# Attention and a mixture of experts on one core: the first iteration's row maxima in two halves, its transfers reordered, the root table loaded ahead, the fills respaced, the last output in thirds

## Chip, core and metric

The kernel runs on one core of a Trainium2 chip. The metric is the time of the core in microseconds (us), the median of several runs. The engines are TensorE (PE, its weight loads PEld), VectorE (DVE), ScalarE (ACT), GpSimd (POOL) and SyncE (SP), which issues most DMAs. Each takes its instructions strictly in the order of its own program; between engines only semaphores order the work. What an engine waits for holds up everything behind it on that engine.

## What is computed

Input x has 2 batches of 1024 tokens with 128 features. Cut to what matters:

```python
xn = layernorm(x)
# branch 1: 16 heads of 8, cosine attention (unit q and k), no mask
q, k, v = heads(xn @ Wq.T), heads(xn @ Wk.T), heads(xn @ Wv.T)
cos_out = softmax(g_scale * l2norm(q) @ l2norm(k).T) @ v
# branch 2: rmsnorm, rotary causal attention (16 query, 4 key heads), then 4 experts, top 2
h = xn + causal_softmax(rope(q2) @ rope(k2).T / sqrt(8)) @ v2 @ wo
probs = softmax(rmsnorm(h, g2) @ gate)
ffn_out = h + sum_e comb[e] * ((silu(f @ w1[e]) * (f @ w3[e])) @ w2[e])
return x + cos_out + ffn_out
```

## The kernel before

**Stages.** A first part reads x, normalises it (two roots per token, `roots_of`, L632), projects four chunks of 512 tokens and writes each query and key value as two rounded halves into `parts_cos` and `parts_rope`. Then come eight iterations (two batches, four groups of four heads). The experts follow, four chunks of four experts, and the output goes out in four DMAs (L480).

**An iteration** has 52 steps. Steps 0 to 31 are the cosine scores (two halves of the 1024 queries, eight key tiles, two pairs of heads), steps 32 to 37 the causal scores of queries 0 to 511 and steps 38 to 51 those of queries 512 to 1023. A step is two or four products on PE (`score_step`, L1335) into one of two double banks, one exponential on ACT (L726), and, some steps later, a value unit on PE (`value_unit`, L1354) that adds exponentials times values in bank 4. The score of step n needs the exponential of step n-2 to be done, since it writes the same banks. At the end of a half DVE copies the sums (`copy_sums`, L1009).

**The causal shift.** The cosine scores have a fixed shift; the causal ones need each query's row maximum. So 18 jobs ("max") a group compute all causal scores an extra time on PE (`fill_banks`, L1265, two fills of a 512-column bank each) and reduce them on DVE (`empty_max`: L891 for full tiles, L887 with the mask for those on the diagonal). `MAX_FILLS` says which query tiles a fill holds: fills 4, 5 and 6 are the ones with query tiles 0 to 3 (fill 5 has tile 5 besides). After the last job `shift_of_maxima` (three short DVE instructions, L987 to L995) makes the shift, PE transposes it (job "neg_max", L1298), DVE copies it to `neg_max_t` (L974), and SP writes it with four DMAs (L471) into two rows of `q_causal_t`. The score of step 32 waits for these DMAs (`neg_max_laid`).

**The order.** `jobs_of` gives each extra job of PE a step by hand, and DVE empties the banks in the same order: the 18 jobs of iteration 0 stand in steps 6 to 27 (`FIRST_MAX_STEPS`), while every later iteration gets ten of its jobs in the iteration before it (`EARLY_STEPS`) and eight in steps 8 to 22 (`MAX_STEPS`). Jobs "cos" and "rope" transpose the operands of the next iteration, which SP spreads over rows by 20 and by 14 DMAs (`lay_out_cos`, `lay_out_rope`, L420); "out" transposes the sums. All jobs share banks 5, 6 and 7 in turn, so a max job, which takes two of them, waits until DVE has read the first bank of the max job before it. Steps 2, 3 and 4 of iteration 0 also hold idle products (`warm_up`, L1218), as does the start of the program (23 of them).

**Scratch.** The first part's buffers lie in `probs`, so the exponentials of steps 2, 4 and 6 of iteration 0 wait for the last halves (`write_second_cos_halves`, L875, and `write_second_rope_halves`, L869, on DVE). POOL clears the second set of operands meanwhile (`clear_rows(1)`, then a cast into `q_cos_t1`, L588, and a memset of `k_cos_t1`, L590).

## Time and profile before

| | us |
|---|---|
| runs shown | 667.32, 667.39, 670.66 (median 667.39) |
| the profiled execution | 668.55 |
| its span, first to last instruction | 666.8 |
| granted clock of TensorE, mean | 0.995 of 2.4 GHz |
| busy: PE / ACT / DVE / POOL | 624.2 / 465.0 / 377.3 / 105.4 |
| first exponential of iteration 0 | 53.09 |
| iteration 0 (from first exponential to first exponential) | 68.67 |
| iteration 3 | 57.17 |

PE's busy time holds modelled ends and some waiting inside the queue, so it is no measure of how full PE is. The rows with "[0.65 <-DVE ...]" are of more use: the idle time of an engine ahead of that row, and what ended it. The trace's times start at the first instruction; the profiled execution is 1.16 us above the median of the runs shown.

### The profile page before, as it was taken

How to read it: one execution, taken by the hardware profiler on the slowest of the kernel's cores; microseconds unless marked ns; L12 is line 12 of the kernel's file. 1: busy time of each engine (PE TensorE's matmuls, PEld its weight loads, DVE VectorE, ACT ScalarE, POOL GpSimd, SP SyncE). 2: the span in 40 equal slices, each digit the busy share in tenths (PEclk: the TensorE clock that was granted, in tenths of full speed). 3: DMA queues.
4: the chain of work that ended last, by engine and by line, in shares of the span. 5: the costliest groups of instructions: out<-in, count | busy, mean ns of one | idle time of the engine just before them, and what ended most of it. 6: DMA issues, size and time to landing. Idle time of an engine off the chain costs nothing.

```text
span 666.8 us, 11655 instructions
## 1 busy us (share of the span) xinstructions
PE 624.2 (94%) x4222; PEld 289.9 (43%) x4222; DVE 377.3 (57%) x1094; ACT 465.0 (70%) x531; POOL 105.4 (16%) x257
## 2 busy tenths in 40 slices
PE   7878889999999999999999999999999899999996
PEld 6555333333333343333333333343333456565664
DVE  6897875564655556556555554655552366533433
ACT  1567768888898888889889888988988634422221
POOL 4584002102100310210021021022001310000000
PEclk9889999999999999999999999999999999999999
DMA  3002213113031220407222040221000000000000
GB/s 89 1 6 43 36 19 61 26 24 57 11 49 22 45 39 11 65 5 186 34 34 49 3 64 13 37 43 25 1 3 1 1 0 1 17 0 17 1 16 16
DMA packets 17527, 19.52 MB, mean 29 GB/s; under 512 B 6720, under 2 KB 14144, under 8 KB 17472
## 3 DMA queue, kind: packets, MB, share of 16 engines
q1 hardware_dynamic: 15072, 18.50, 15.6%
q8 instruction: 34, 0.56, 0.4%
q10 hardware_dynamic: 2400, 0.30, 0.3%
q14 instruction: 21, 0.17, 0.1%
HBM read 3.84 MB, written 1.05 MB: 7 GB/s over the span
## 4 chain that ended last, share of the span: by engine, by line
PE 77%; DVE 16%; issue 3%; ACT 2%; DMA 1%; SPq 0%; POOL 0%; DVEq 0%; ACTq 0%; POOLq 0%
PE ps L1354 28%; PE ps L1335 19%; PE ps L1440 7%; PE ps L1265 6%; PE ps L1425 5%; PE ps L1426 5%; PE ps L1302 3%; DVE neg_piece L891 3%; DVE masked_scores L887 3%; DVE out_t L1009 2%; PE ps L1288 1%; ACT probs L726 1%; PE ps L1284 1%; DVE probs L1201 1%; DVE xn L825 1%
## 5 line engine op out<-in xcount | busy, mean ns | idle before, releaser
L726 ACT ACTIVATE probs<-ps 128x1024 f32<-128x1024 f32 (+2 forms) x416 | 393.7, 991 | 73.9 <-PE ps L1335 68.3
L887 DVE CUSTOM_DVE_ANT_0 masked_scores<-ps,mask_q 128x384 bf16<-128x384 f32 (+3 forms) x256 | 111.6, 487 | 67.9 <-PE ps L1265 67.5
L1354 PE MATMUL ps<-probs,v_cos_pad 128*32 128x512 f32 x1024 | 136.4, 605 | 0.0
L1335 PE MATMUL ps<-q_cos_t,k_cos_t 64*128 64x512 f32 x512 | 121.2, 472 | 1.4 <-ACT probs L726 1.4
L601 POOL TENSOR_SCALAR_AFFINE_SELECT probs<-probs 128x512 f32<-128x512 f32 x64 | 40.5, 638 | 404.9 <-ACT probs L726 404.9
L1335 PEld LDWEIGHTS ps<-q_cos_t,k_cos_t 64*128 64x128 f32 x512 | 47.7, 184 | 116.8 <-ACT probs L726 75.1
L891 DVE TENSOR_REDUCE neg_piece<-ps 128x1 f32<-128x512 f32 x128 | 82.1, 684 | 20.0 <-PE ps L1265 20.0
L775 ACT ACTIVATE probs<-ps 128x512 f32<-128x512 f32 x48 | 28.5, 596 | 79.3 <-PE ps L1426 71.7
L1265 PE MATMUL ps<-k_causal_t,q_causal_t 33*128 33x512 f32 (+3 forms) x384 | 63.9, 370 | 18.5 <-DVE neg_piece L891 10.6
L1354 PE MATMUL ps<-probs,v_causal_pad 128*32 128x512 f32 (+3 forms) x768 | 78.5, 496 | 0.3 <-POOL probs L601 0.3
L1335 PE MATMUL ps<-q_causal_t,k_causal_t 64*128 64x512 f32 (+3 forms) x384 | 72.4, 404 | 3.9 <-ACT probs L726 2.3
L1201 DVE TENSOR_TENSOR probs<-probs,ps 128x512 f32<-128x512 f32 x48 | 32.9, 686 | 63.5 <-ACT probs L775 59.0
L1335 PEld LDWEIGHTS ps<-q_causal_t,k_causal_t 64*128 64x128 f32 x384 | 34.5, 184 | 76.9 <-issue 43.5
L1425 PE MATMUL ps<-probs,parts_cos 128*128 128x512 f32 x96 | 49.5, 598 | 0.2
L1265 PEld LDWEIGHTS ps<-k_causal_t,q_causal_t 33*128 33x128 f32 x384 | 34.9, 186 | 32.7 <-DVE neg_piece L891 18.4
L1440 PEld LDWEIGHTS ps<-parts_rope,probs 128*128 128x128 f32 x384 | 44.5, 192 | 10.6 <-DVE probs L1201 10.6
L1426 PE MATMUL ps<-probs,parts_cos 128*128 128x512 f32 x96 | 49.0, 592 | 0.0
L1440 PE MATMUL ps<-parts_rope,probs 128*128 128x128 f32 x384 | 45.9, 276 | 2.1 <-DVE probs L1201 2.0
L1009 DVE COPY out_t<-ps 128x512 f32<-128x512 f32 x32 | 22.1, 690 | 34.1 <-PE ps L1354 34.1
L1354 PEld LDWEIGHTS ps<-probs,v_cos_pad 128*32 128x32 f32 x1024 | 20.1, 108 | 34.2 <-issue 25.6
L907 DVE RECIPROCAL recip<-ps 128x16 f32<-128x16 f32 x32 | 8.2, 258 | 43.2 <-PE ps L1302 43.2
L1426 PEld LDWEIGHTS ps<-probs,parts_cos 128*128 128x128 f32 x96 | 18.2, 190 | 23.0 <-issue 23.0
(153 smaller groups left out, 468.6 us busy)
## 6 DMA issues: line engine op xcount, KB each, us to landing
q_causal_t<-parts_t_rope SPq DMA_DIRECT2D x64, 64.0 KB
q_cos_t<-parts_t_cos SPq DMA_DIRECT2D x56, 64.0 KB
k_cos_t<-parts_t_cos SPq DMA_DIRECT2D x28, 64.0 KB
k_cos_t<-parts_t_cos SPq DMA_DIRECT2D x56, 32.0 KB
...
```

Source lines behind the costliest of these rows:

```text
L601: pool.affine_select(out=triangle, in_=triangle, compare_op=ALU.is_ge, fill=0.0, base=0, pattern=[[0, GROUP], [1, P]], channel_multiplier= ...
L726: act.activation(step_probs(n), step_scores(n), ACT.Exp).then_inc(probs_ready, 1)
L887: ins = dve.tensor_tensor_reduce(out=masked_scores[:, head % 2, at:at + keys], in0=scores, in1=mask_q[:, BANK - keys:BANK], scale=-1.0, sc ...
L891: ins = dve.tensor_reduce(to, scores, AX.X, ALU.max, negate=True)
L1009: dve.tensor_copy(out_t[:, half * BANK:(half + 1) * BANK], acc).then_inc(sums_copied, 1)
L1201: dve.tensor_tensor(hidden[e % 2][:, h, :], gated[k % 2], ps[:, 2 + k % 2, :], ALU.mult)\
L1265: ins = pe.matmul(aux(m + i)[:, at - keys:at], rounded(q_causal_t[it % 2][rows, pair, t * P:(t + 1) * P]), rounded(k_causal_t[it % 2][rows ...
L1335: ins = pe.matmul(slot(n)[:, i, at:at + width], rounded(keys[:, j * P:(j + 1) * P]), rounded(queries[:, q0:q0 + width]), start=True, stop= ...
L1354: ins = pe.matmul(acc[32 * h:32 * h + 32, lo:], v, unit_probs(n)[:, h, lo:], start=j == 0, stop=True, skip_group_check=True)
L1425: pe.matmul(ps[:, k % 2, :], w_1[:, e, h * P:(h + 1) * P], tokens, start=True, stop=True)
L1426: pe.matmul(ps[:, 2 + k % 2, :], w_3[:, e, h * P:(h + 1) * P], tokens, start=True, stop=True)\
L1440: ins = pe.matmul(ps[:, 4 + e % 2, t * DIM:(t + 1) * DIM], hidden[e % 2][:, h, t * P:(t + 1) * P], w_2[:, e * HT + h, :], start=h == 0, st ...
```

## The change

In words: (1) the dummy root `load_table(2, Sqrt)` runs ahead of `roots_of(0)`. (2) POOL waits for the last halves of the first part before it clears the second set of operands. (3) The idle products of steps 3 and 4 are gone. (4) In iteration 0 the jobs of fills 4 to 6 come first, then a shift for queries 0 to 511 alone, then the other 12 jobs and a shift for queries 512 to 1023; step 32 waits for the first and step 38 for the second. Each half of the shift is written by eight DMAs of one row. Jobs "cos" of iteration 1 come ahead of jobs "rope", and SP's order follows: cos, first half's shift, rope, second half's shift. The early jobs of iteration 1 stand in steps 37 to 50. (5) In the other iterations the jobs that stood in neighbouring steps are moved apart. (6) The last expert's output products go by thirds of the hidden units, each of the four token tiles in a bank of its own, and the last output goes out in two DMAs.

```diff
-EARLY_STEPS = (30, 32, 34, 35, 41, 42, 46, 48, 49, 51)
-MAX_STEPS = (8, 10, 12, 14, 16, 18, 19, 22)
-FIRST_MAX_STEPS = (6, 7, 8, 10, 11, 13, 14, 16, 17, 18, 19, 20, 21, 22, 23, 25, 26, 27)
+EARLY_STEPS = (30, 32, 34, 36, 38, 40, 42, 44, 47, 49)
+MAX_STEPS = (8, 10, 12, 14, 16, 18, 20, 22)
+FIRST_MAX_JOBS = (tuple(n for n, (pair, fill) in enumerate(MAX_JOBS) if fill in (4, 5, 6)),
+                  tuple(n for n, (pair, fill) in enumerate(MAX_JOBS) if fill not in (4, 5, 6)))
+FIRST_MAX_STEPS = ((6, 8, 9, 11, 13, 14), (16, 17, 19, 21, 22, 24, 25, 27, 28, 30, 31, 33))
+FIRST_EARLY_STEPS = (37, 39, 40, 42, 43, 44, 46, 47, 49, 50)
+HALF_1_STEP = COS_STEPS + 6
...
     if it == 0:
-        out += [(step, 0, ("max", 0, n)) for n, step in enumerate(FIRST_MAX_STEPS)]
-        out += [(24, 0, ("out", 0, 0)), (29, 0, ("neg_max", 0, 0)), (12, 0, ("rope", 1, 0)), (15, 0, ("rope", 1, 1))]
-        out += [(step, 0, ("cos", 1, n)) for n, step in enumerate((28, 30))]
+        for half in range(2):
+            out += [(step, 0, ("max", 0, n)) for n, step in zip(FIRST_MAX_JOBS[half], FIRST_MAX_STEPS[half])]
+        out += [(17, 0, ("neg_max", 0, 0)), (35, 0, ("neg_max", 0, 1)), (24, 0, ("out", 0, 0))]
+        out += [(7, 0, ("cos", 1, 0)), (10, 0, ("cos", 1, 1)), (20, 0, ("rope", 1, 0)), (23, 0, ("rope", 1, 1))]
...
+            def lay_out_first_shifts(half):
+                sp.wait_ge(aux_read, fills_through("neg_max", 0, half))
+                for h in range(GROUP):
+                    for s in range(HALVES):
+                        row = (h % 2) * HEAD_ROWS + SHIFT_ROW + s
+                        first = 2 * SEQ_TILES * h + SEQ_TILES * s + CT * half
+                        sp.dma_start(q_causal_t[0][row:row + 1, h // 2, half * BANK:(half + 1) * BANK],
+                                     neg_max_t[first:first + CT, :]).then_inc(neg_max_laid, 16)
...
+                if it == 0:
+                    lay_out_cos(1)
+                    lay_out_first_shifts(0)
+                    lay_out_rope(1)
+                    lay_out_first_shifts(1)
+                    continue
...
+            pool.wait_ge(cos_halves, CHUNKS)
+            pool.wait_ge(rope_halves, CHUNKS)
             clear_rows(1)
...
             act.wait_ge(constants_made, 4)
+            load_table(2, ACT.Sqrt)
             roots_of(0)
...
                 if n == 2:
                     pe.wait_ge(other_rows_copied, 4)
-                if 2 <= n <= 4:
                     warm_up(WARM_UP, 5)
                 if n % STEPS == COS_STEPS:
-                    pe.wait_ge(neg_max_laid, (it + 1) * LAID["neg_max"])
+                    pe.wait_ge(neg_max_laid, neg_max_through(shifts_of(it) if it else 1))
+                if n == HALF_1_STEP:
+                    pe.wait_ge(neg_max_laid, neg_max_through(2))
...
+            def last_down():
+                c, e = CHUNKS - 1, EXPERTS - 1
+                pe.wait_ge(experts_done["outputs_summed"], c * EXPERTS + (e + 1))
+                for h in range(HT):
+                    pe.wait_ge(experts_done["hidden"], c * (EXPERTS * HT) + (e * HT + max(h, 1) + 3))
+                    for t in range(CT):
+                        ins = pe.matmul(ps[:, last_banks[t], t * DIM:(t + 1) * DIM],
+                                        hidden[e % 2][:, h, t * P:(t + 1) * P], w_2[:, e * HT + h, :],
+                                        start=h == 0, stop=h == HT - 1, skip_group_check=True)
+                        if h == HT - 1:
+                            ins.then_inc(experts_done["last_tiles"], 1)
```

First place, PE in iteration 0 around the shift that the score of step 32 waits for, before: L1298 transposes the shift, L1265 with `k_causal_t1` is an early job of iteration 1, L1335 with `q_causal_t0` of 512 columns is step 32 and then 33.

```order
L1298 MATMUL ps<-ident,neg_max_parts 128x128
L1354 MATMUL ps<-probs,v_cos_pad 32x512 x4
L1335 MATMUL ps<-q_cos_t0,k_cos_t0 128x512 x2
L1284 MATMUL ps<-ident,parts_cos 128x128 x4
L1265 MATMUL ps<-k_causal_t1,q_causal_t1 128x512 x2
L1335 MATMUL ps<-q_cos_t0,k_cos_t0 128x512 x2
L1354 MATMUL ps<-probs,v_cos_pad 32x512 x4
L1335 MATMUL ps<-q_causal_t0,k_causal_t0 128x512 x2
```

The same engine in the changed kernel, around its second transpose of a shift (L1360); L1398 with 128x256 is step 36, with 128x128 step 37, and with 128x512 step 38, which waits for the second half; L1327 is a max job, L1417 a value unit.

```order
L1398 MATMUL ps<-q_causal_t0,k_causal_t0 128x384 x4
L1360 MATMUL ps<-ident,neg_max_parts 128x128
L1398 MATMUL ps<-q_causal_t0,k_causal_t0 128x256 x4
L1417 MATMUL ps<-probs,v_causal_pad0 32x512 x4
L1398 MATMUL ps<-q_causal_t0,k_causal_t0 128x128 x4
L1364 MATMUL ps<-ident,out_t 128x128 x4
L1327 MATMUL ps<-k_causal_t1,q_causal_t1 128x512 x2
L1398 MATMUL ps<-q_causal_t0,k_causal_t0 128x512 x2
L1417 MATMUL ps<-probs,v_causal_pad0 32x384 x4
```

What moved: between a shift's transpose and the score that waits for it stood two value units, two scores and two jobs; in the changed kernel one value unit, two short scores and two jobs.

Second place, SP in iteration 0, before: the last rope rows of iteration 1, the shift (L471), the first of the 20 cos transfers.

```order
L420 DMA k_causal_t1<-parts_t_rope 16x1024
L420 DMA k_causal_t1<-parts_t_rope 8x1024 x2
L420 DMA q_causal_t1<-parts_t_rope 16x1024 x8
L471 DMA q_causal_t0<-neg_max_t 2x8x128 x4
L420 DMA k_cos_t1<-parts_t_cos 16x1024
```

The same engine in the changed kernel, from the last cos transfers of iteration 1 on; L487 is `lay_out_first_shifts`.

```order
L442 DMA q_cos_t1<-parts_t_cos 16x1024 x2
L487 DMA q_causal_t0<-neg_max_t 1x4x128 x8
L442 DMA k_causal_t1<-parts_t_rope 16x1024
L442 DMA k_causal_t1<-parts_t_rope 8x1024 x2
L442 DMA q_causal_t1<-parts_t_rope 16x1024 x8
L487 DMA q_causal_t0<-neg_max_t 1x4x128 x8
```

What moved: cos stands ahead of rope, and one group of four transfers for the shift has become two groups of eight, the second behind the rope rows.

## Rows read from the trace of the kernel before

**Rows 1.** Busy time by stretch: us, then each engine's busy us and count, clock.

```profile
53.09:121.76 68.67, 60.76 (x448) 25.38 (x450) 49.51 (x127) 50.64 (x55) 11.29 (x26) 1.00 0.22 35
236.36:293.53 57.17, 55.09 (x421) 21.15 (x417) 32.37 (x101) 49.24 (x54) 7.87 (x25) 1.00 0.21 34
```

**Rows 2.** Timeline of the start: start us, us, engine, line, names, count, [idle before].

```profile
2.30 8.09 PEld L1218 LDWEIGHTS ps<-ident 128*128 128x128 f32 x46 [2.30 <-POOL mask_q L492]
...
7.42 1.28 ACT L632 ACT_TABLE_LOAD   x1 [7.42 <-DVE roots L815]
...
12.85 2.96 PE L1236 MATMUL ps<-w_qk,probs 128*128 128x416 f32 x8
...
28.70 4.76 PE L1236 MATMUL ps<-w_qk,probs 128*128 128x416 f32 x8 [2.10 <-DVE probs L836]
```

**Rows 3.** Busy time by stretch, as in the first group, two stretches at half clock.

```profile
28.85:32.26 3.41, 3.41 (x6) 1.63 (x7) 3.41 (x3) 1.09 (x3) 3.41 (x3) 0.50 0.00 0
...
45.92:49.32 3.40, 3.40 (x12) 2.31 (x9) 2.65 (x4) 1.85 (x4) 3.36 (x7) 0.50 0.10 16
```

**Rows 4.** Timeline, steps 0 to 6 of iteration 0: DVE, POOL and ACT.

```profile
53.49 2.60 POOL L588 CAST q_cos_t<-rest_of_q 128x2048 fp32r<-128x2048 f32 x1
...
54.26 2.91 DVE L875 TENSOR_TENSOR parts_cos<-probs,parts_cos 128x1024 fp32r<-128x1024 f32 x1
...
57.21 1.03 ACT L726 ACTIVATE probs<-ps 128x1024 f32<-128x1024 f32 x1 [2.20 <-DVE parts_cos L875]
...
59.21 1.23 DVE L875 TENSOR_TENSOR parts_cos<-probs,parts_cos 128x1024 fp32r<-128x1024 f32 x1 [1.30 <-ACT parts_cos L672]
```

**Rows 5.** Waits of PE, 62.7 to 100.5 (steps 6 to 32): total us, times, longest.

```profile
PE ps L1265 <- DVE neg_piece L887: 3.1, 4, 1.0
PE ps L1265 <- DVE neg_piece L891: 1.5, 3, 0.6
```

**Rows 6.** Timeline of the shift in iteration 0; last line is the chain that ended last.

```profile
95.49 0.28 DVE L974 COPY neg_max_t<-ps 64x128 f32<-64x128 f32 x1
95.80 2.69 SPq L471 DMA_DIRECT2D q_causal_t<-neg_max_t  x4
...
98.17 1.28 DVE L891 TENSOR_REDUCE neg_piece<-ps 128x1 f32<-128x512 f32 x2
...
100.48 1.94 ACT L726 ACTIVATE probs<-ps 128x1024 f32<-128x1024 f32 x2 [1.29 <-PE ps L1335]
...
97.88 1.95 DMA q_causal_t<-neg_max_t
```

**Rows 7.** Timeline of PE in iteration 3, steps 19 to 21.

```profile
256.69 0.50 PE L1265 MATMUL ps<-k_causal_t,q_causal_t 33*128 33x512 f32 x2 [0.65 <-DVE neg_piece L887]
257.02 0.40 PE L1335 MATMUL ps<-q_cos_t,k_cos_t 64*128 64x512 f32 x2
257.36 1.07 PE L1354 MATMUL ps<-probs,v_cos_pad 128*32 128x512 f32 x8
258.35 0.49 PE L1335 MATMUL ps<-q_cos_t,k_cos_t 64*128 64x512 f32 x2
```

**Rows 8.** Timeline of ACT there, steps 17 to 20.

```profile
254.47 4.08 ACT L726 ACTIVATE probs<-ps 128x1024 f32<-128x1024 f32 x4
```

**Rows 9.** Waits of PE in iteration 3 (236.4 to 293.5).

```profile
PE ps L1265 <- DVE neg_piece L891: 1.3, 3, 0.6
PE ps L1265 <- DVE neg_piece L887: 0.6, 1, 0.6
```

**Rows 10.** Timeline of the end: the last expert's sums, products and output.

```profile
659.86 1.12 DVE L1189 SCALAR_TENSOR_TENSOR x_tok<-ps,comb,x_tok 128x128 f32<-128x128 f32 x4
...
659.99 2.94 PE L1440 MATMUL ps<-parts_rope,probs 128*128 128x128 f32 x24 [1.41 <-DVE probs L1201]
662.98 1.13 DVE L1189 SCALAR_TENSOR_TENSOR x_tok<-ps,comb,x_tok 128x128 f32<-128x128 f32 x4 [2.00 <-PE ps L1440]
664.13 0.37 SPq L480 DMA_DIRECT2D out_dram<-x_tok  x1
```

More of the change, by code:

```diff
@@ L142, in jobs_of @@
     if more:
-        out += [(step, 0, ("max", it + 1, n)) for n, step in enumerate(EARLY_STEPS)]
+        out += [(step, 0, ("max", it + 1, n)) for n, step in enumerate(EARLY_STEPS if it else FIRST_EARLY_STEPS)]
     return sorted(out, key=lambda x: x[:2])
@@ L199, in fills_through, with shifts_of, neg_max_through @@
     return FIRST_FILL[n] + (2 if job[0] == "max" else 1)
+def shifts_of(it):
+    return it + 2
 WEIGHT_STEPS = 21
-LAID = {"cos": 16 * 5 * GROUP, "rope": 16 * (2 * GROUP + 6), "neg_max": 16 * GROUP}
+LAID = {"cos": 16 * 5 * GROUP, "rope": 16 * (2 * GROUP + 6), "neg_max": 16 * GROUP, "first_neg_max": 16 * 2 * GROUP}
+def neg_max_through(shifts):
+    return min(shifts, 2) * LAID["first_neg_max"] + max(shifts - 2, 0) * LAID["neg_max"]
 def build(nc, x, wq_cos, wk_cos, wv_cos, g_scale, g1, g2, wq, wk, wv, wo, gate, w1, w2, w3,
@@ L474, in _ @@
                     lay_out_cos(it + 1)
-            for c in range(CHUNKS):
+            for c in range(CHUNKS - 1):
                 b, t0 = divmod(c * CT, SEQ_TILES)
@@ L481, in _ @@
                   .then_inc(experts_done["stored"], 16)
-            sp.wait_ge(experts_done["stored"], 16 * CHUNKS)
+            for t in range(TILES - CT, TILES, 2):
+                b, t0 = divmod(t, SEQ_TILES)
+                dst = out[b, t0 * P:(t0 + 2) * P, :].rearrange("(t p) d -> p t d", p=P)
+                sp.wait_ge(experts_done["last_tiles_summed"], t + 2 - (TILES - CT))
+                sp.dma_start(dst, x_tok[:, t * DIM:(t + 2) * DIM].rearrange("p (t d) -> p t d", t=2))\
+                  .then_inc(experts_done["stored"], 16)
+            sp.wait_ge(experts_done["stored"], 16 * (CHUNKS + 1))
         @block.gpsimd
@@ L978, in empty_banks, with shift_of_maxima @@
                         empty_max(m + i, it, 2 * pair + i, fill)
-                    if a == len(MAX_JOBS) - 1:
-                        shift_of_maxima(m + 2, it)
+                    if it == 0 and a in (FIRST_MAX_JOBS[0][-1], FIRST_MAX_JOBS[1][-1]):
+                        half = a == FIRST_MAX_JOBS[1][-1]
+                        shift_of_maxima(m + 2, half + 0, slice(half * CT, (half + 1) * CT))
+                    elif a == len(MAX_JOBS) - 1:
+                        shift_of_maxima(m + 2, it + 1, slice(0, SEQ_TILES))
                 else:
                     normalise(m, it, a)
-            def shift_of_maxima(read, it):
+            def shift_of_maxima(read, shifts, tiles):
                 dve.wait_ge(aux_read, read)
-                dve.tensor_tensor(neg_max[:, :, :], neg_piece[:, :, :, 0], neg_piece[:, :, :, 1],
+                dve.tensor_tensor(neg_max[:, :, tiles], neg_piece[:, :, tiles, 0], neg_piece[:, :, tiles, 1],
                                   ALU.min).then_inc(neg_max_steps, 1)
                 halves = neg_max_parts[:, 0:2 * GROUP * SEQ_TILES].rearrange("p (h s t) -> p s h t", h=GROUP, s=HALVES)
-                dve.wait_ge(neg_max_steps, it * 3 + 1)
-                if it:
-                    dve.wait_ge(aux_filled, fills_through("neg_max", it - 1, 0))
-                dve.tensor_copy(rounded(halves[:, 0]), neg_max[:, :, :]).then_inc(neg_max_steps, 1)
-                dve.wait_ge(neg_max_steps, it * 3 + 2)
-                dve.tensor_tensor(rounded(halves[:, 1]), neg_max[:, :, :], halves[:, 0], ALU.subtract)\
-                   .then_inc(neg_max_steps, 1)
+                dve.wait_ge(neg_max_steps, shifts * 3 + 1)
+                if shifts:
+                    dve.wait_ge(aux_filled, fills_through("neg_max", max(shifts - 2, 0), 1 if shifts == 2 else 0))
+                dve.tensor_copy(rounded(halves[:, 0, :, tiles]), neg_max[:, :, tiles]).then_inc(neg_max_steps, 1)
+                dve.wait_ge(neg_max_steps, shifts * 3 + 2)
+                dve.tensor_tensor(rounded(halves[:, 1, :, tiles]), neg_max[:, :, tiles], halves[:, 0, :, tiles],
+                                  ALU.subtract).then_inc(neg_max_steps, 1)
             def copy_sums(n):
@@ L1180, in add_expert @@
             def add_expert(c, e):
-                dve.wait_ge(experts_done["down_products"], c * EXPERTS + (e + 3))
+                last = (c, e) == (CHUNKS - 1, EXPERTS - 1)
+                if not last:
+                    dve.wait_ge(experts_done["down_products"], c * EXPERTS + (e + 3))
                 if e == 0:
@@ L1188, in add_expert @@
                     at = (c * CT + t) * EXPERTS + e
+                    if last:
+                        dve.wait_ge(experts_done["last_tiles"], t + 1)
+                    bank = last_banks[t] if last else 4 + e % 2
                     ins = dve.scalar_tensor_tensor(
-                        out=acc_t, in0=ps[:, 4 + e % 2, t * DIM:(t + 1) * DIM], scalar=comb[:, at:at + 1], in1=acc_t,
+                        out=acc_t, in0=ps[:, bank, t * DIM:(t + 1) * DIM], scalar=comb[:, at:at + 1], in1=acc_t,
                         op0=ALU.mult, op1=ALU.add)
-                ins.then_inc(experts_done["outputs_summed"], 1)
+                    if last:
+                        ins.then_inc(experts_done["last_tiles_summed"], 1)
+                if not last:
+                    ins.then_inc(experts_done["outputs_summed"], 1)
             for c in range(CHUNKS):
```

22 lines of the change are left out of this document (13 added, 9 removed).

## Prediction

> **What bounds the kernel now.** I read the stretches first. Iteration 3 takes 57.17 us and iteration 0 takes 68.67 [rows 1], so 11.5 us lie in the first iteration alone, and iterations 1 to 7 look like iteration 3. Inside an iteration PE and ACT set the pace by turns: two cosine steps on PE are two scores and a value unit, and a score follows a max job after 0.33 us, a value unit follows a score after 0.34, the next score follows the unit after 0.99 [rows 7]; with a job among them that is some 1.9 us. ACT starts its exponentials 0.92 apart when nothing holds it (two in 1.94, one lasting 1.02) [rows 6], so it needs 1.84. A job on PE thus costs little where ACT leads and up to 0.35 where PE leads. DVE sits behind both: a max job takes it 1.28 [rows 6], and PE waits where two jobs follow each other too closely [rows 5, 9].
>
> **Part by part.** The sum is made against the profiled execution.
>
> *A, the root table: -1.3.* The load of 1.28 us stands ahead of the first roots on ACT [rows 2]; ahead of it ACT only issues DMAs, so in its new place the load is hidden by the statistics that DVE still makes. Of the 1.28 PE can't use all: its 23 idle products, which are unchanged, last until 10.39 (2.30 + 8.09) [rows 2], and the first transposes already follow them at once. What moves up is the first projection, from 12.85 to about 11.75, since it need no longer wait behind the second chunk's transposes: -1.1. The rest of the first part hangs on that projection and moves with it; a little more is won where it meets the second stretch at half clock (45.92 to 49.32) [rows 3] later in its queue: -0.2. Bounds -1.0 and -1.9.
>
> *B, POOL's wait: -1.6.* The first long L875 takes 2.91 us while POOL's cast runs beside it, the second, alone, 1.23 [rows 4]. The exponential of step 2 waits for the first one. With POOL held back this gives 1.68, less a little. POOL's clearing then runs beside reductions out of PSUM and ends, by my count, before DVE has the cos rows ready for SP. The idle products of steps 3 and 4 are free to go, as PE waits there anyway; the price if their cover is gone is a drop of the clock, since PE then idles some 2.0 us between steps 4 and 5, about the 2.10 that stand ahead of the half-clock stretch from 28.85 on [rows 2, 3]. I do not charge it; it would cost 1. Bounds -0.6 and -1.7.
>
> *C, steps 6 to 32: -4.1.* PE waits 3.1 + 1.5 us for DVE's reductions there, and ACT 1.29 for the score of step 32, which waits for the shift [rows 5, 6]: 5.9 in all. The 18 jobs now have 28 steps in place of 22, and step 32 needs only the first half's rows, which SP has written long before (20 cos transfers and eight of the shift end some 7 us earlier). Jobs that still follow too closely stand at steps 8/9, 16/17 (with the transpose of the shift behind), 24/25 and 30/31; at 0.4, 0.65, 0.5 and 0.2 they leave 1.8. DVE then has about 29 us of work in 34. Bounds -2.5 and -5.0.
>
> *D, the second half's shift: +4.9.* This wait is new. Behind the last job (step 33) DVE reduces, makes the shift, and, by the order of its program, copies the sums before it copies the transposed shift. Then SP issues eight transfers in place of four. Four take 2.69 us, 0.67 each, and the last one has landed 1.95 after its start [rows 6]: from the copy's end to the last landing 7 x 0.67 + 1.95 = 6.65 us, plus 0.03 until SP starts. From the transpose on, PE has only the transpose itself, step 36, one unit, step 37, an "out" and one max job: 0.35 + 0.35 + 1.0 + 0.3 + 0.6 + 0.3 = 2.9 us. The copy ends 0.9 after the transpose begins, so the rows are there 7.6 us after it, and PE stands for 4.7; everything behind step 38 on PE stands with it, and ACT and DVE run dry. Refilling costs 0.2 more. Eight smaller transfers have no row: the shortest issue of another transfer from SBUF is 0.37 [rows 10], which gives 7 x 0.41 + 1.95 = 4.8 and a wait of 2.9; at 0.74 an issue the wait is 5.2. I take 0.67, the same tile, queue and pair of memories. Bounds +3.1 and +5.4.
>
> The Trainium skill (DMA: Bandwidth & Descriptors, "Rules for kernel authors") speaks against this edit: many small transfers should be made one large one, as below 64 KB one pays mostly overhead, and these hold 2 KB each. By bytes alone the eight would cost no more than the four they replace (half the bytes), and D would be about +2.1; by the rule they cost twice as much. No row here shows the smaller form.
>
> *E, crowding behind step 38: +2.5.* Nine early jobs stand there now, six before. Three more at 0.35 are 1.05. They stand in runs (39/40, 42/43/44, 46/47, 49/50), where the follower waits until DVE has read a bank; such a follower costs up to 0.65 [rows 7, 9]. Before there were two runs. I count 0.6, 0.7, 0.7 and 0.1 for the four, less 0.65 for the old two: +1.45. Bounds +1.0 and +3.5.
>
> *F, the clock: +0.9.* PE idles 4.7 us in D. An idle time of 2.10 stands ahead of a stretch of 3.4 us at 1.2 GHz, where a projection took 4.76 in place of 2.96 [rows 2, 3]. The same stretch behind step 38 would cost PE up to 1.7, of which waits for ACT hide about half. Bounds 0 and +1.7.
>
> *G, the respaced jobs of iterations 1 to 7: -3.2.* PE waits 1.3 + 0.6 = 1.9 us an iteration for reductions [rows 9], but not all of it is there to win. In steps 17 to 20 ACT works without a pause (four exponentials in 4.08) [rows 8]; the second of them, step 18's, ends near 256.5, and step 20's score can't be written before. So of the wait of 0.65 [rows 7], which begins at 256.04, some 0.45 would be a wait for ACT instead: 0.2 is won. Going through steps 34 to 51 in the same way I find the wait at 35 turned into one for step 34's exponential (0.1 to 0.2 won) and those at 42 and 49 traded against jobs that delay units at 38 and 40 and a wait for step 48's exponential; the next iteration's step 2 comes out 0.3 earlier. That is 0.5 an iteration for six iterations and 0.2 for the last, which has no early jobs. Bounds -1.0 and -5.5.
>
> *H, the end: -2.0.* PE stands 1.41 us for the last hidden third, then needs 2.94, then DVE 1.13 [rows 10]. By thirds the first two (16 of 24 passes) fit into that standing time and the start of the DVE's previous sums. The last third begins at about 660.2 and its first tile is there at 660.7; DVE is free at 660.98 (659.86 + 1.12) and ends at 662.1 in place of 664.11. The output starts by two, the second DMA as much later than the sum as now; each holds half the bytes. Bounds -1.6 and -2.3.
>
> Sum: -1.3 - 1.6 - 4.1 + 4.9 + 2.5 + 0.9 - 3.2 - 2.0 = **-3.9**. The profiled execution's 668.55 would become 664.65; it lies 1.16 above the median, so the median goes from 667.39 to **663.5**.
>
> **Rivals.** *1, the second half arrives in time.* If the small transfers are issued in about 0.4 us and the runs of E hide behind the wait they follow, D + E + F is near +2.5 in place of +8.3, and the time 657.7. For it: the shortest issues; against it: every transfer of this tile took 0.6 to 0.7. *2, the respacing wins nothing.* ACT's double bank is what PE meets next in all three places, G is -0.5 and the time 666.2. For it: only 0.2 of 0.65 could be found in the place I followed in full; against it: in steps 48 to 51 PE leads. *3, the clock stays low (slower than before).* After 4.7 us of idling PE runs in short bursts between waits for ACT; if half clock lasts to the end of iteration 0, some 17 us at half rate cost about 7.5 in place of 0.9, and the time is 670.1, or 671 and more if step 5 starts low too. [...] For it: the runs of E; against it: neither low stretch of the trace is longer than 3.4 us [rows 3]. *4, the halves don't do what they say:* SP's list (20 + 8 + 14 transfers at 0.64 to 0.67) ends about 3 us before the second shift is ready; if it ran later the wait of D would grow one for one.
>
> **Chances.** Forecast 0.55, rival 1 0.22, rival 2 0.13, rival 3 0.07, rival 4 0.03. Faster or slower by over 0.5% means 3.3 us, about what can be told from no change: below 664.05, above 670.7. The forecast lies only 0.55 under that line, so its own terms put it on either side: 0.53 of its chance below. With rival 1 that makes 0.52 faster; slower is most of rival 3 and some of 4, 0.06; the rest, 0.42, is the same. The range reaches to rival 1's neighbourhood and over rival 2: 658.5 to 667.0.
>
> **What would show it.** A: the first projection near 11.75. B: L875 near 1.23 and step 6's exponential 1.6 us nearer to step 0's. C: step 32's exponential 41.5 to 42.5 us after step 0's in place of 47.4 (100.48 less 53.09) [rows 1, 6]. D: one long wait of PE for `neg_max_t`'s DMAs ahead of step 38, 4 to 5 us, with eight issues of 0.6 to 0.7 ahead of it; a wait under 3 means rival 1. E and F: from step 38 to the next iteration 3 to 4 us more than now, with a half-clock stretch in it. G: iterations 1 to 6 near 56.7; 57.1 means rival 2. H: DVE's last sum 2.0 earlier against the last projection. The forecast is wrong in its core if iteration 0 is more than 2 us shorter than now; I expect 70 to 72 in place of 68.7.

## The result and the profile after

The changed kernel takes 674.18 us (median; 671.37 to 678.76) against 667.4 for the kernel before on the same chips: a ratio of 1.0068, 95% interval 1.0047 to 1.0089. It is slower; 663.5 was forecast. (The quotient of the two medians is larger, 1.010, since nine of the 17 runs of the kernel before lie at 667.3 to 667.4 and the other eight 1 to 9 us above.) Single runs lie the higher the lower TensorE's mean granted clock was in them (671.4 at 0.985 to 0.987, 678.8 at 0.972), so every ratio below is against runs of the kernel before on the same chip.

The profiled execution took 675.7, its span is 673.97 against 666.82. The same stages of both traces, busy time by stretch (us, then each engine's busy us and count, TensorE's granted clock, DMA share, GB/s): up to the first exponential, from there to step 6's, to step 32's, to step 38's, to the next iteration's first, and from the last exponential to the end. Before:

```profile
0.00:53.09 53.09, 42.29 (x220) 32.89 (x221) 43.39 (x101) 24.57 (x38) 34.33 (x67) 0.94 0.16 35
53.09:62.79 9.70, 8.34 (x63) 5.08 (x61) 6.75 (x5) 7.26 (x9) 4.75 (x3) 1.00 0.31 51
62.79:100.48 37.69, 32.38 (x231) 12.38 (x227) 29.91 (x93) 25.50 (x26) 0.00 (x0) 1.00 0.15 25
100.48:106.49 6.01, 5.66 (x46) 2.35 (x46) 4.90 (x9) 4.98 (x7) 3.22 (x17) 1.00 0.55 85
106.49:121.76 15.27, 14.39 (x120) 5.56 (x116) 7.96 (x21) 12.91 (x14) 3.31 (x7) 1.00 0.20 32
...
522.17:666.82 144.65, 136.60 (x656) 83.89 (x651) 66.43 (x186) 45.28 (x77) 6.77 (x6) 1.00 0.03 8
```

And after, where the fourth and fifth rows show the loss, and the clock 0.71 beside it:

```profile
0.00:54.26 54.26, 41.05 (x220) 31.68 (x221) 43.79 (x102) 24.87 (x39) 32.21 (x65) 0.94 0.17 34
54.26:61.99 7.73, 5.32 (x38) 2.31 (x39) 4.81 (x5) 7.25 (x9) 1.49 (x1) 1.00 0.39 64
61.99:96.35 34.36, 31.17 (x225) 12.02 (x223) 27.45 (x87) 25.27 (x26) 4.79 (x4) 1.00 0.31 49
96.35:107.59 11.24, 6.18 (x45) 2.49 (x45) 4.85 (x13) 4.97 (x6) 4.60 (x20) 0.85 0.13 22
107.59:130.72 23.13, 21.39 (x130) 7.66 (x126) 13.09 (x33) 12.98 (x15) 1.90 (x3) 0.71 0.00 1
...
530.40:673.97 143.57, 137.81 (x656) 85.38 (x651) 66.54 (x186) 45.35 (x77) 6.76 (x6) 0.99 0.03 8
```

By stage: +1.17, -1.97, -3.33, +5.23, +7.86, then -0.72 for iterations 1 to 7 (400.41 to 399.69 in all) and -1.08 at the end; the sum is the +7.15 of the spans. Steps 0 to 32 won nearly what was forecast (5.3 of 5.7); steps 38 to 51 lost far more, and the first part lost where it should have won.

In steps 0 to 32, timeline of DVE and of ACT (answers to [rows 4] and to ACT's row in [rows 6]), and then PE's waits for DVE (answer to [rows 5]):

```profile
55.16 1.22 DVE L924 TENSOR_TENSOR parts_cos<-probs,parts_cos 128x1024 fp32r<-128x1024 f32 x1
...
96.35 3.35 ACT L775 ACTIVATE probs<-ps 128x1024 f32<-128x1024 f32 x4 [1.27 <-PE ps L1398]
```

```profile
PE ps L1327 <- DVE neg_piece L936: 1.5, 2, 0.7
PE ps L1327 <- DVE neg_piece L940: 0.9, 2, 0.5
```

The last halves' instruction takes 1.22 in place of 2.91. PE waits 2.4 for DVE in place of 4.6. But ACT still stands 1.27 ahead of step 32's exponential (1.29 before): its score no longer waits for the shift, but stands behind a max job that waited 0.74 for DVE.

The other answer to [rows 6] is the shift of the second half, timeline of the changed kernel (start us, us, engine, line, names, count, [idle before]):

```profile
100.10 5.39 SPq L487 DMA_DIRECT2D q_causal_t<-neg_max_t  x8
...
106.69 0.79 PE L1398 MATMUL ps<-q_causal_t,k_causal_t 64*128 64x512 f32 x2 [4.20 <-DMA q_causal_t<-neg_max_t]
...
116.18 1.94 PE L1417 MATMUL ps<-probs,v_causal_pad 128*32 128x512 f32 x8
...
121.54 1.07 PE L1417 MATMUL ps<-probs,v_causal_pad 128*32 128x512 f32 x8
```

Eight issues at 0.67, PE stands 4.20 us ahead of step 38, and behind it a value unit takes 1.94 in place of 1.07. The stretches at 1.2 GHz, answer to [rows 3], by stretch:

```profile
11.98:15.38 3.40, 3.40 (x8) 1.84 (x7) 2.84 (x18) 0.81 (x2) 0.00 (x0) 0.50 0.01 2
...
104.14:121.19 17.05, 13.87 (x66) 4.64 (x66) 7.13 (x11) 6.92 (x7) 0.00 (x0) 0.50 0.01 2
534.22:537.62 3.40, 3.40 (x16) 3.05 (x15) 1.14 (x1) 1.13 (x2) 0.59 (x1) 0.50 0.00 0
```

A fourth, from 46.11 to 49.52, has its counterpart in [rows 3]. The long one fills most of steps 38 to 51; the first lies on the first projection, the last on the start of the experts. The timeline of the start answers [rows 2]:

```profile
2.29 6.56 PEld L1280 LDWEIGHTS ps<-ident 128*128 128x128 f32 x46 [2.29 <-POOL mask_q L537]
...
4.68 1.28 ACT L678 ACT_TABLE_LOAD   x1 [4.68 <-issue]
...
11.57 0.77 PE L1288 MATMUL ps<-ident,xn 128*128 128x128 f32 x4 [1.29 <-DVE xn L874]
...
12.13 4.58 PE L1298 MATMUL ps<-w_qk,probs 128*128 128x416 f32 x8
...
19.86 2.97 PE L1298 MATMUL ps<-w_qk,probs 128*128 128x416 f32 x8
...
29.42 3.06 PE L1298 MATMUL ps<-w_qk,probs 128*128 128x416 f32 x8 [2.10 <-DVE probs L885]
```

The table is loaded ahead, and the first projection begins at 12.13 (12.85 before, [rows 2]), but takes 4.58 where the next takes 2.97. The idle products end at 8.85, not at 10.39: the granted clock rose at 5.15 here and at 8.37 in the trace before, on the same instructions. The Trainium skill (TensorE: Matmul & The Clock Gate, "What's actually happening") says that the moment of this rise varies from run to run, by half a microsecond either way. The two traces agree that it varies, but the 3.22 us between them are more than that figure allows. The third projection stands 2.10 us, as in [rows 2], and yet runs at 2.4 GHz (3.06, in place of 4.76): the same idle time brought a stretch in one trace and none in the other.

For iteration 3, the waits of PE (us in all, times, longest), answer to [rows 9], and one place on its timeline, answer to [rows 7, 8]:

```profile
PE ps L1398 <- ACT probs L775: 2.1, 5, 0.5
```

```profile
262.12 4.81 ACT L775 ACTIVATE probs<-ps 128x1024 f32<-128x1024 f32 x5 [0.18 <-PE ps L1398]
...
265.15 0.50 PE L1398 MATMUL ps<-q_cos_t,k_cos_t 64*128 64x512 f32 x2 [0.54 <-ACT probs L775]
```

The 1.9 us of waits for DVE are gone to the last, and 2.1 us of waits for ACT stand in their place. The end, answer to [rows 10]:

```profile
668.01 2.86 PE L1516 MATMUL ps<-parts_rope,probs 128*128 128x128 f32 x24
...
669.45 2.28 DVE L1248 SCALAR_TENSOR_TENSOR x_tok<-ps,comb,x_tok 128x128 f32<-128x128 f32 x8
671.24 0.89 SPq L525 DMA_DIRECT2D out_dram<-x_tok  x2
```

DVE's last sums follow the ones before without a gap, where they waited 2.00.

### The profile page after: what moved, and what is told of

Same layout as the page of the kernel before. It is cut to its first block, busy times and chain, and to the rows that moved or that the text cites. A ratio compares the mean times of both kernels' runs of the same rounds, so it can differ in the third digit from the quotient of the medians.

```text
span 674.0 us, 11630 instructions
## 1 busy us (share of the span) xinstructions
PE 627.0 (93%) x4199; PEld 289.5 (43%) x4199; DVE 377.6 (56%) x1098; ACT 463.6 (69%) x532; POOL 104.5 (16%) x257
## 4 chain that ended last, share of the span: by engine, by line
PE 76%; ACT 10%; DVE 9%; issue 3%; DMA 1%; SPq 1%; POOL 0%; ACTq 0%; DVEq 0%; POOLq 0%
PE ps L1417 27%; PE ps L1398 20%; ACT probs L775 9%; PE ps L1503 6%; PE ps L1488 5%; PE ps L1489 5%; PE ps L1327 4%; PE ps L1364 2%; PE ps L1350 1%; PE ps L1346 1%; DVE probs L1263 1%; DVE xn L874 1%; PE ps L1298 1%; SPq L487 1%; DVE parts_cos L924 1%
## 5 line engine op out<-in xcount | busy, mean ns | idle before, releaser
L1417 PE MATMUL ps<-probs,v_cos_pad 128*32 128x512 f32 x1024 | 136.4, 605 | 0.0
L1398 PE MATMUL ps<-q_cos_t,k_cos_t 64*128 64x512 f32 x512 | 122.4, 478 | 7.4 <-ACT probs L775 7.1
L1398 PEld LDWEIGHTS ps<-q_cos_t,k_cos_t 64*128 64x128 f32 x512 | 47.6, 183 | 126.5 <-ACT probs L775 89.1
L1398 PE MATMUL ps<-q_causal_t,k_causal_t 64*128 64x512 f32 (+3 forms) x384 | 74.1, 424 | 16.6 <-ACT probs L775 12.4
L1417 PE MATMUL ps<-probs,v_causal_pad 128*32 128x512 f32 (+3 forms) x768 | 81.6, 513 | 0.3 <-POOL probs L649 0.3
L1398 PEld LDWEIGHTS ps<-q_causal_t,k_causal_t 64*128 64x128 f32 x384 | 33.5, 188 | 96.4 <-ACT probs L775 63.1
L1327 PE MATMUL ps<-k_causal_t,q_causal_t 33*128 33x512 f32 (+3 forms) x384 | 61.5, 357 | 3.4 <-DVE neg_piece L940 1.9
L1503 PEld LDWEIGHTS ps<-parts_rope,probs 128*128 128x128 f32 x360 | 41.7, 192 | 8.3 <-DVE probs L1263 8.3
L1503 PE MATMUL ps<-parts_rope,probs 128*128 128x128 f32 x360 | 42.9, 276 | 0.7 <-DVE probs L1263 0.6
L1327 PEld LDWEIGHTS ps<-k_causal_t,q_causal_t 33*128 33x128 f32 x384 | 36.8, 190 | 8.6 <-DVE neg_piece L940 3.9
L1417 PEld LDWEIGHTS ps<-probs,v_cos_pad 128*32 128x32 f32 x1024 | 20.1, 108 | 34.0 <-issue 27.8
L1417 PEld LDWEIGHTS ps<-probs,v_causal_pad 128*32 128x32 f32 x768 | 17.0, 110 | 25.0 <-issue 14.8
```

The source lines that it names most:

```text
L1327: ins = pe.matmul(aux(m + i)[:, at - keys:at], rounded(q_causal_t[it % 2][rows, pair, t * P:(t + 1) * P]), rounded(k_causal_t[it % 2][rows ...
L1398: ins = pe.matmul(slot(n)[:, i, at:at + width], rounded(keys[:, j * P:(j + 1) * P]), rounded(queries[:, q0:q0 + width]), start=True, stop= ...
L1417: ins = pe.matmul(acc[32 * h:32 * h + 32, lo:], v, unit_probs(n)[:, h, lo:], start=j == 0, stop=True, skip_group_check=True)
L1503: ins = pe.matmul(ps[:, 4 + e % 2, t * DIM:(t + 1) * DIM], hidden[e % 2][:, h, t * P:(t + 1) * P], w_2[:, e * HT + h, :], start=h == 0, st ...
```

## The experiments

The theory after the result: PE's 4.2 us of standing ahead of step 38 bring the long stretch at 1.2 GHz, and that stretch is what the forecast missed. The rival: the nine early jobs and PE's turns with ACT cost the 7.9 us at any clock.

| run | edit | ratio to before, 95% interval |
|---|---|---|
| e1 | changed, 30 idle products ahead of step 38 | 1.0022 (0.9997 to 1.0047) |
| e5 | changed, 18 idle products there | 0.9998 (0.9977 to 1.0019) |
| e13 / e14 / e15 | changed, 4 / 9 / 13 there | 1.0051 (1.0025 to 1.0077) / 1.0016 (0.9991 to 1.0042) / 0.9994 (0.9969 to 1.0019) |
| e2 | changed, four transfers a half | 0.9941 (0.9916 to 0.9965) |
| e3 | changed, halves undone | 0.9916 (0.9884 to 0.9948) |
| e4 | changed, 32 idle products at the start | 1.0053 (1.0029 to 1.0077) |
| e7 | before, root table ahead | 0.9970 (0.9943 to 0.9997) |
| e8 / e9 | before, POOL's wait without / with idle products of steps 3, 4 | 1.0004 (0.9983 to 1.0025) / 0.9996 (0.9969 to 1.0023) |
| e6 | halves, four transfers, second half's jobs earlier | 0.9908 (0.9875 to 0.9941) |
| e10 / e12 | e6 and products ahead of step 5 / and more in the first part | 0.9901 (0.9869 to 0.9933) / 0.9905 (0.9872 to 0.9938) |
| e11 | e3 and products ahead of step 5 | 0.9957 (0.9933 to 0.9981) |

**Is it the clock? (e1, e5)** The wait stays; PE multiplies the identity meanwhile, into the banks that step 38 will write.

```diff
+                if n == HALF_1_STEP:
+                    warm_up(30, SLOTS[SLOT[n]][0])
+                    pe.wait_ge(neg_max_laid, neg_max_through(2))
```

> The changed kernel with 30 idle products on PE, in the banks that step 38 will write, ahead of its wait for the second half's rows; the wait itself stays. Theory (clock): PE's idle 4.2 us there bring the stretch at 1.2 GHz from 104.13 to 121.20, and it is this that makes the time from step 38's exponential to the next iteration's first 23.13 us in place of 15.27. With PE kept at work the stretch goes, that time is about 17.5 (15.3 and the 2.5 forecast for the crowding), and the median comes to 668 to 669.5. Rival (crowding): nine early jobs and PE's turns with ACT cost the 7.9 at either clock; that time stays at 22 to 23 and the median at 673 to 674.

With 30 the products took 6.96 us and ended well after the rows were there, so the stage ahead of step 38 grew to 13.58; behind it, without a stretch at 1.2 GHz, step 38 to the next iteration took 17.88. The median, 672.0, lies above the expected one, but on that chip the kernel before itself took 670.57. So the same with 18:

> As the run with 30 idle products ahead of step 38, with 18: the 30 took 6.96 us, 0.23 each, and ended 2.7 us after the rows were there. Theory (clock): 18 take 4.2 us, the length of the wait; the time from step 32's exponential to step 38's falls from 13.58 to 11.2 to 11.5, that from step 38's to the next iteration's first stays at 17.9 with no stretch at 1.2 GHz behind it, and the time against the kernel before is 0.3% shorter than with 30, about 0.999 of it. Rival: products that stop short of the rows leave PE standing long enough for the clock to fall after all; then the second number is 22 to 23 and the ratio 1.005.

Timeline of PE there, and then the last stage by stretch:

```profile
102.14 4.29 PE L1280 MATMUL ps<-ident 128*128 128x128 f32 x36
106.36 0.50 PE L1399 MATMUL ps<-q_causal_t,k_causal_t 64*128 64x512 f32 x2
```

```profile
106.97:124.86 17.89, 15.59 (x130) 6.11 (x122) 12.87 (x33) 12.89 (x15) 1.90 (x3) 1.00 0.00 1
```

Step 38's exponential comes 10.91 after step 32's, hardly earlier than in the changed kernel (11.24), yet what follows takes 17.89 in place of 23.13, at a clock of 1.00. Of the 7.86 us, 5.24 go with the clock; the 2.6 left at full clock are the crowding, with the refill behind the wait, which no run tells apart. The rival, that all 7.9 come at any clock, falls; the loss against the kernel before is gone (0.9998).

**How long must PE stand? (e13, e14, e15)** The same edit with 4, 9 and 13 products.

> The changed kernel with 4 idle products ahead of step 38's wait, some 0.9 us, so that PE stands about 3.3 us in place of 4.2; all else, the crowding behind it too, is as in the changed kernel. Theory (length of the idle time): 3.3 us still bring a long stretch at 1.2 GHz, 10 to 17 us, and step 38 to the next iteration stays at 21 to 23. Rival (bursts): it is PE's work in bursts behind step 38 that keeps the clock low, so any stretch that begins there lasts to the end of the crowded steps, whatever the idle time: 17 us in all three of these runs.

> The same with 9 products, 2.1 us, so that PE stands about 2.1. Theory: as in the run with four transfers, where PE stood 2.3 us, one stretch of 3.41 us, and 18.5 to 19.5 from step 38 to the next iteration; against the kernel before 1.000 to 1.002. Rival (bursts): 10 us or more at 1.2 GHz and 21 to 23, 1.005.

> The same with 13 products, 3.0 us, so that PE stands about 1.2. Theory: no stretch behind step 38, or one of 3.41 us at most; 17.9 to 19 to the next iteration, 0.999 to 1.001 of the kernel before. Rival (bursts): if a stretch begins at all it lasts 10 us or more, 21 to 23.

Step 38's score in the three, one row each:

```profile
105.74 0.79 PE L1399 MATMUL ps<-q_causal_t,k_causal_t 64*128 64x512 f32 x2 [3.06 <-DMA q_causal_t<-neg_max_t]
```

```profile
105.96 0.49 PE L1399 MATMUL ps<-q_causal_t,k_causal_t 64*128 64x512 f32 x2 [1.98 <-DMA q_causal_t<-neg_max_t]
```

```profile
107.16 0.49 PE L1399 MATMUL ps<-q_causal_t,k_causal_t 64*128 64x512 f32 x2 [1.06 <-DMA q_causal_t<-neg_max_t]
```

The stretch at 1.2 GHz behind it, by stretch, for the first two (the third has none there):

```profile
105.44:119.08 13.64, 12.72 (x60) 4.50 (x64) 6.58 (x11) 6.93 (x7) 0.00 (x0) 0.50 0.00 1
```

```profile
107.21:117.44 10.23, 9.61 (x50) 3.75 (x46) 5.84 (x9) 5.47 (x7) 0.00 (x0) 0.50 0.01 2
```

So 4.20, 3.06, 1.98 and 1.06 us of standing stand ahead of 17, 13.6, 10.2 and 0 us at 1.2 GHz, and step 38 to the next iteration takes 23.1, 22.6, 21.5 and 17.9. The longer PE stood, the longer the stretch, as the theory had it; but for 1.98 us it gave 3.41 (it took e2's standing for 2.3 us, where the row below has 1.46), and the long ones all end 9.5 to 10.6 us before the next iteration, near the end of the crowded steps, as the bursts of the rival would have it. Nor does the idle time settle the length: e4 (below) leaves this wait as it is in the changed kernel, and its trace has 4.17 us of standing and 13.65 at 1.2 GHz, in place of 4.20 and 17.07. Its row of step 38's score, and its stretch:

```profile
107.37 0.79 PE L1398 MATMUL ps<-q_causal_t,k_causal_t 64*128 64x512 f32 x2 [4.17 <-DMA q_causal_t<-neg_max_t]
```

```profile
107.36:121.01 13.65, 13.02 (x64) 4.50 (x64) 6.89 (x11) 6.92 (x7) 0.00 (x0) 0.50 0.00 1
```

At about 2 us it is open whether a stretch comes at all: ahead of step 5 PE stands 1.80 to 1.99 us in eleven traces (the changed kernel's and e1 to e6, e8, e13 to e15), and a stretch at 1.2 GHz follows in six of them (e4, e5, e8, e13 to e15), none in five. The mean granted clock over all runs of each kernel keeps the order: 0.982 for the changed kernel, then 0.986, 0.9895 and 0.992 for e13 to e15, and 0.992 for e5, where PE doesn't stand. e14's trace is from one of the lowest of its ten runs (0.985; 0.985 to 0.995), so its 10.2 us are long for that kernel. What ends such a stretch stays open.

**Eight issues or four? (e2)** The shift's columns are ordered so that a head's eight rows of a half are neighbours.

```diff
-                    for s in range(HALVES):
-                        row = (h % 2) * HEAD_ROWS + SHIFT_ROW + s
-                        first = 2 * SEQ_TILES * h + SEQ_TILES * s + CT * half
-                        sp.dma_start(q_causal_t[0][row:row + 1, h // 2, half * BANK:(half + 1) * BANK],
-                                     neg_max_t[first:first + CT, :]).then_inc(neg_max_laid, 16)
+                    row = (h % 2) * HEAD_ROWS + SHIFT_ROW
+                    first = 2 * SEQ_TILES * h + 2 * CT * half
+                    sp.dma_start(q_causal_t[0][row:row + 2, h // 2, half * BANK:(half + 1) * BANK],
+                                 neg_max_t[first:first + 2 * CT, :]).then_inc(neg_max_laid, 16)
...
```

> The changed kernel with each half of the first shift in four transfers of two rows in place of eight of one row (the columns of the transposed shift are set in another order, so that a head's eight rows of a half are neighbours). Theory: an issue costs 0.67 whatever it holds, so the issues take 2.7 in place of 5.39 and PE's wait ahead of step 38 is 1.5 in place of 4.2. If the clock then stays at 2.4 GHz, the time from step 38's exponential to the next iteration is about 17.5 and the median 666 to 667.5; if 1.5 us of idling still bring the long stretch at 1.2 GHz, the wait alone is won and the median is 671 to 672. Rival (by bytes): the larger transfers take as much longer as they hold more, the wait stays at 4 and the median at 674.

```profile
98.57 2.69 SPq L486 DMA_DIRECT2D q_causal_t<-neg_max_t  x4
...
102.43 0.70 PE L1401 MATMUL ps<-q_causal_t,k_causal_t 64*128 64x512 f32 x2 [1.46 <-DMA q_causal_t<-neg_max_t]
```

```profile
102.57:105.97 3.40, 3.40 (x16) 1.08 (x16) 0.22 (x1) 1.66 (x2) 0.00 (x0) 0.50 0.00 0
```

An issue costs 0.67 with 4 KB as with 2 KB, and as with the 8 KB of the kernel before ([rows 6]); by bytes the eight would have taken no longer than these four. The rule that the prediction held against the edit (the Trainium skill, DMA: Bandwidth & Descriptors, "Rules for kernel authors") is borne out: 2.69 against 5.39. PE stands 1.46, one stretch of 3.41 follows, and step 38 to the next iteration takes 19.04. The ratio is 0.9941: this edit alone turns the loss into a gain.

**Without the halves (e3).** The kernel before with the four other parts: root table, POOL's wait, respacing, last output.

```diff
-        for half in range(2):
-            out += [(step, 0, ("max", 0, n)) for n, step in zip(FIRST_MAX_JOBS[half], FIRST_MAX_STEPS[half])]
+        out += [(step, 0, ("max", 0, n)) for n, step in enumerate(FIRST_MAX_STEPS)]
...
```

> The changed kernel with the halves of iteration 0 undone: its 18 jobs, its one shift, the order of SP and the early jobs' table as in the kernel before but for the respaced table; the root table, POOL's wait, the idle products, the respacing and the last output by thirds stay. Theory: all of the loss lies in the halves, and what stays is worth what the two traces show (first exponentials 2.0 nearer, respacing 0.7, end 1.0, the first part 0 to 1.1): median 663 to 664. Rival (the first part): the 1.17 us by which the changed kernel's first exponential came later belong to the root table's place, and then the median is 665 or more, with the first exponential at 54 again.

Median 664.7 on a chip where the kernel before took 670.57. Its trace has the first exponential at 51.67, 7.89 to step 6, 66.87 for iteration 0, 399.82 for the others and 142.22 for the end. All of the loss came with the halves as the changed kernel lays them out; the rival on the first part falls.

**The halves without the wait (e6).** Four transfers, the second half's jobs up by one or two steps, and its transpose from step 35 to 33.

```diff
-FIRST_MAX_STEPS = (..., (16, 17, 19, 21, 22, 24, 25, 27, 28, 30, 31, 33))
-FIRST_EARLY_STEPS = (37, 39, 40, 42, 43, 44, 46, 47, 49, 50)
+FIRST_MAX_STEPS = (..., (16, 17, 19, 20, 22, 23, 25, 26, 27, 28, 30, 31))
+FIRST_EARLY_STEPS = (35, 37, 39, 41, 42, 44, 45, 47, 49, 50)
```

> The halves kept, with four transfers a half, the second half's twelve jobs moved up by one or two steps (16, 17, 19, 20, 22, 23, 25, 26, 27, 28, 30, 31), its transpose from step 35 to 33, and the next iteration's early jobs spread over steps 35 to 50. Theory: the rows land before step 38's score is due, PE does not stand, the clock stays at 2.4 GHz; 42.5 to 43 us from the first exponential to step 32's, 6.1 to 6.8 on to step 38's, 17 to 17.5 on to the next iteration, so 66 to 67 for iteration 0, the same as without halves (66.87) and 0.989 to 0.993 of the kernel before. Rival: the jobs, closer again, make PE wait for reductions as in the kernel before, the first number is 44 or more and iteration 0 over 68.

The stages ahead of and behind step 38's exponential:

```profile
95.14:101.70 6.56, 5.43 (x45) 2.39 (x47) 3.45 (x10) 5.03 (x6) 3.14 (x17) 1.00 0.01 3
101.70:117.71 16.01, 15.14 (x128) 5.81 (x120) 12.77 (x33) 12.73 (x15) 3.36 (x8) 1.00 0.00 1
```

No wait, no stretch, and with the early jobs spread the last stage is 0.7 longer than in the kernel before, in place of 2.6. To step 32 it takes 43.46, half a microsecond more than expected; iteration 0 takes 66.02. At 0.9908 it beats both kernels, but not e3 (0.9916) by anything that can be told.

**The first part and the lead (e7, e4).** First e7, on the kernel before, then e4, on the changed one.

```diff
             act.wait_ge(constants_made, 4)
+            load_table(2, ACT.Sqrt)
             roots_of(0)
```

```diff
-EARLY_WARM_UP, BETWEEN_CHUNKS, WARM_UP = 23, 8, 6
+EARLY_WARM_UP, BETWEEN_CHUNKS, WARM_UP = 32, 8, 6
```

> The kernel before with the root table's load moved ahead of the statistics, and nothing else. Theory: the first part is 0.7 to 1.1 us shorter wherever the clock is the same (in the two traces the first projection began at 12.13 and 12.85), so 0.9985 of the time before. Rival (clock): the earlier first transposes leave PE standing sooner and bring a stretch at 1.2 GHz into the first projection in some runs, which costs 1.6 there: 0.9995 to 1.001.

> The changed kernel with 32 idle products at the start in place of 23. Theory: in the profiled run the idle products ended at 9.04, PE stood for 0.59 and 1.29 us around the first transposes, and the first projection ran at 1.2 GHz (4.58 us in place of 2.96); nine more products cover that time, the projection takes 2.96, the first exponential is at 52 to 52.7 and the median 671.5 to 673. Rival: the stretch at 1.2 GHz comes from the waits behind the transposes whatever stands ahead of them; then the first exponential stays at 54 or the products hold the transposes up, and the median stays at 674 or rises by up to 1.

In e7's trace the first exponential stands at 51.66 in place of 53.09, with stretches at 1.2 GHz at 28.2 and 45.2, as in [rows 3] (28.85, 45.92): the load's place is worth 1.43 where the clock is the same, and the time went down by 0.3%. e4 missed: its idle products end at 12.40 in place of 8.85 and hold the transposes up, as its rival had it, so that the first projection runs at 2.4 GHz but begins at 13.76 in place of 12.13. The first exponential comes at 53.28, its trace has stretches at 39.1 and 59.6 besides, and the time did not move by anything that can be told.

**POOL's wait (e8, e9).** Both have the edit shown; e8 also takes out the idle products of steps 3 and 4.

```diff
+            pool.wait_ge(cos_halves, CHUNKS)
+            pool.wait_ge(rope_halves, CHUNKS)
             clear_rows(1)
```

> The kernel before with POOL's wait for the last halves and without the idle products of steps 3 and 4, and nothing else. Theory: from the first exponential to step 32's 45.6 in place of 47.4 (what the run without halves showed), all of it ahead of step 6, so 0.9973 of the time before. Rival: without those idle products PE's clock falls in steps 4 to 8 in some runs and half of the gain or more is lost: 0.9985 or more.

> The kernel before with POOL's wait for the last halves alone; the idle products of steps 3 and 4 stay. Theory (cover): in the run with both edits PE stood 1.95 us ahead of step 5 and a stretch at 1.2 GHz followed (59.3 to 62.7), which took back most of the gain; with the products kept PE does not stand there, from the first exponential to step 6's it is 7.8 to 8.6 us in place of 9.7, and the time is 0.9975 to 0.9985 of before. Rival (in the way): 1.6 us of products now lie ahead of scores whose banks come free earlier, and delay steps 4 to 6 by as much as the wait gives; then that time is over 9 and the ratio 0.9995 to 1.0005.

e8's timeline at step 5 and the stage from the first exponential to step 6's:

```profile
58.87 0.50 PE L1337 MATMUL ps<-q_cos_t,k_cos_t 64*128 64x512 f32 x2 [1.95 <-ACT probs L729]
59.30 1.93 PE L1356 MATMUL ps<-probs,v_cos_pad 128*32 128x512 f32 x8
```

```profile
53.02:62.06 9.04, 6.52 (x37) 2.62 (x37) 4.95 (x5) 7.26 (x9) 2.67 (x3) 0.85 0.37 59
```

Without the idle products PE stands 1.95 us and the value unit behind runs at 1.2 GHz: 9.04 in place of the 7.9 that the same edits reach at full clock (e3). With the products kept (e9) the stage is 8.75: 1.60 us of them lie ahead of step 4's score, and ACT stands 1.12 for it. In both, much of the gain of 1.8 is given back, and neither can be told from the kernel before.

**Products ahead of step 5 (e10, e11, e12).** In e6 (e10) and in e3 (e11); in e12 also 16 in place of 8 ahead of two projections.

```diff
+                if n == 5:
+                    warm_up(7, 5)
```

> The tuned halves with seven idle products ahead of step 5, where PE stands 1.99 us in that run. Theory: they take 1.6 us of time that PE waits anyway, the stretch at 1.2 GHz behind step 5 no longer comes in any run, the first exponential to step 6's stays at 7.9, and runs at the lower mean clock get rarer: 0.988 to 0.991 of before. Rival: it is phase alone that decides; nothing changes, 0.991.

> The kernel without halves, with the same seven idle products ahead of step 5. Theory: as with the halves tuned, no stretch at 1.2 GHz behind step 5; the time is within 0.2% of that run, so the halves are worth under 1 us even where PE never stands for them. Rival (halves pay): the tuned halves are faster by 0.3% or more, as iteration 0 took 66.02 there and 66.87 without halves.

> The tuned halves with the products ahead of step 5 and, in the first part, 16 idle products in place of 8 ahead of the third and fourth chunk's projections, where PE stands 2.1 and 2.4 us. Theory: the stretch at 1.2 GHz ahead of 32 us goes, which costs about 1.7 in a projection, so 51.0 to first exponential at best and 0.987 to 0.990 of before. Rival: the longer run of products holds up a projection or only moves the stretch to a later place; no gain, 0.990 or more.

e10 and e12 are as e6, within their intervals: e10's 0.9901 fits its theory and its rival alike, and e12 shows no gain, as its rival had it. In e6's and e3's own traces no stretch follows step 5, so there was nothing to win in them. e11 came out above e3 (0.9957 against 0.9916, with intervals that overlap), not within 0.2% as expected: its trace has 6.8 us at 1.2 GHz from 78.1 on, behind waits of PE for DVE of 1.01 and 0.74 us. Why those waits, which e3's trace has with the same lengths, brought the clock down there and not in e3's trace stays open, and with it whether the halves pay by sparing them.

## Why the prediction was wrong

- **F, the clock, is the term that failed:** +0.9 forecast, bound 1.7; it is 5.24 (23.13 less e5's 17.89), for a stretch of 17.07 us. I took the length of the stretch from the only two that the trace showed, 3.41 us, and their cause from an idle time of 2.10; the wait that I had forecast myself was twice that. Rival 3 came nearest: it named the long stretch and its 17 us, but let it last to the end of the iteration (it ended 9.5 us before), put its cost at 7.5 and its time at 670.1, 4 us short. It got 0.07, because "neither low stretch of the trace is longer than 3.4 us": rows of 2.1 us of idling cannot speak for 4.7. That it is the clock is shown (e5); why the stretch lasts so long is not.
- **G, the respacing:** -3.2 forecast, -0.72 measured. Rival 2 is what happened: the waits for DVE went and waits for ACT's banks came, 2.1 for 1.9. Of the 0.5 an iteration that I had reckoned, iteration 3 won 0.07 (57.17 to 57.10).
- **A, the root table:** -1.3 forecast, -1.43 alone (e7). In the changed kernel's trace the first part is 1.17 longer instead, 2.6 behind e7's; 1.6 of the 2.6 is the first projection, which ran at 1.2 GHz. That was bad luck of this trace: in e1, e2, e5 and e13 to e15, with the same first part, it runs at 2.4 GHz and the first exponential stands at 51.67 to 52.72. The sum held the clock of the first part fixed, and "unchanged" idle products do not end at the same time in every run.
- **B and C, to step 32:** -5.7 forecast, -5.3 measured: 42.1 in place of 47.4, where 41.5 to 42.5 was named. C is short of its 4.1: the 1.29 of ACT ahead of step 32, counted as won, is still 1.27, and PE's waits for DVE leave 2.4 in place of 1.8. B won 1.97 because no stretch followed step 5 in this trace, which was good luck: one follows in five of the seven other traces with B's edits in the changed kernel (e4, e5, e13 to e15), and there the stage to step 6 takes 8.1 to 9.3 in place of 7.73. That is the price that was named and not charged; B by itself (e8) wins nothing that can be told.
- **D, the wait:** 4.7 forecast, 4.20 measured, +5.23 on the stage against +4.9; eight issues of 0.67, as taken. (The lower price was worked with 0.41 an issue, where its row has 0.37; with that the shorter wait is 2.6, not 2.9.) **E, the crowding:** +2.5 forecast, +2.6 measured at full clock (e5), with the refill in it.
- **H, the end:** -2.0 forecast, -2.4 wherever the experts ran at 2.4 GHz (142.2 in e1, e3, e5, e6 against 144.65); in the changed kernel's trace 1.4 of it went to the stretch at 534.

Together: of the 11.05 us between the sum (-3.9) and the spans of the two traces (+7.15), F is 4.3, G and A 2.5 each, H and C 0.9 and 0.8; D, E and B cancel.
